# Attention inside a two-layer kernel: query and key parts copied from SBUF to SBUF, rows of the maxima placed by TensorE and ScalarE

## Chip, cores and metric

The kernel runs on the 8 cores of one Trainium2 chip. Each batch of the two has four cores, and each core computes a quarter of its queries. The time is the device time of the slowest core, in microseconds.

## What is computed

Two layers on x of shape (2, 1024, 256): a state-space mixer with a gated feed-forward part beside it, then causal attention with a quantised linear part beside it. The change touches the attention alone:

```python
def _L1_attn_ref(x, W_qkv, b_qkv, W_out, b_out):
    h, e = 16, 16
    qkv = x @ W_qkv.T + b_qkv
    q, k, v = jnp.split(qkv, 3, axis=-1)          # each reshaped to (b, l, h, e)
    scores = jnp.einsum('bqhe,bkhe->bhqk', q, k) * (1.0 / jnp.sqrt(jnp.float32(e)))
    scores = jnp.where(causal[None, None], scores, -jnp.inf)
    attn = jax.nn.softmax(scores, axis=-1)
    out = jnp.einsum('bhqk,bkhe->bqhe', attn, v).reshape(b, l, d)
    return out @ W_out.T + b_out
x = x + _L1_attn_ref(xn, ...) + _L1_ffn_ref(xn, ...)
```

## The kernel before

The program is written engine by engine, with semaphores set by hand; instructions of one engine run in the order in which they are issued. The sequence is worked off in two spans of 512 tokens (`SPANS`, index s or T). A core has 128 queries of each span.

Queries and keys are held as sums of three bf16 parts. `project_qk` (TensorE) fills a tile, `take_qk` (ScalarE) writes part 0, `split_qk` (VectorE) the rest, `second_part` (ScalarE) part 1, and `third_part` (VectorE in the first span, GpSimd in the second) part 2. The tiles are idx 0 (queries of all heads), 1 (keys of heads 0 to 7) and 2 (keys of heads 8 to 15). All parts lie in `arena_a` (the view `qkp`).

For the scores each part has to stand on given partitions: a stack of six blocks of 16 rows (`BLOCKS`, pairs of a query part and a key part whose products are summed), 96 rows in all, for every head. `qst[T]` is the stack of the queries (tensors `h` and `arena_d`), `kst[s]` that of the keys (`arena_a` and `arena_b`). The block of SyncE issues the DMAs one after another: `store_qk` writes each part to DRAM (`q_d`, `k_d`: 6 DMAs for the queries, 3 for each half of the keys), `load_q` and `load_k` wait for these stores to land and read the stack back in three runs of 48, 32 and 16 rows. That is 21 DMAs in a span.

Attention takes two passes. In the first (`scores_for_max`, steps "look") TensorE makes the scores of a head and VectorE takes the row maximum (`maximum`). `split_max` cuts the negated maxima of a batch of heads into three bf16 parts (`mparts`, 128 queries on partitions). There are six batches: heads 0 to 7 and 8 to 15 of T = 0, and then four heads at a time of T = 1. Step "max" puts them into the stack as rows 96 to 98, against three rows of ones in `kst`, so that the second pass (`scores_less_max`, steps "scores") gets the scores less the maximum from one product: `turn_max` (TensorE) transposes them into `bank_t`, `take_max` (VectorE) copies them to `nm`, and `store_max` (SyncE) moves them by DMA into `qst`. `scores_less_max` waits for that DMA (`m_loaded`). `exponentials` (ScalarE), `values` (TensorE) and the sums of each group of four heads follow; `gather_sums` and `spread_sums` use `bank_t` as well, in the order of the list `turns`.

The order of the work is a list. `AFTER_NORM` and `AFTER_NORM_WORK` hold the steps behind the last layer norm, and `attention_steps` the rest. On TensorE, before:

```python
AFTER_NORM = (
    ...
    + [("look", 0, 6), ("look", 0, 7), ("second", 1, 1), ("k", 1, 2)]
    + [("v", 1, 4), ("max", 1, 0), ("second", 1, 2), ("v", 1, 5)])
```

and then look 8, v 6, look 9, look 10, v 7, looks 11 and 12, residual 0, look 13, scores 0, looks 14 and 15, split 1, scores 1, looks 0 and 1 of T = 1, scores 2, look 2, max 1, scores 3, values 0 and so on. Scores 0 to 2 are group 0 of T = 0, 3 to 5 group 1, 6 to 8 group 2. Lines of the profile: 1786 first-pass scores, 1344 and 1346 maxima, 1357 to 1364 `split_max`, 1808 `turn_max`, 1377 `take_max`, 759 `store_max`, 768 and 772 `store_qk`, 739 `load_rows`, 1973 and 1981 second-pass scores, 1176 `exponentials`, 2001 `values`, 1943 `gather_sums`, 1950 `spread_sums`, 1184 `take_sums`, 1798 and 1014 value tiles (TensorE, ScalarE), 1022 `second_part`, 1332 `split_qk`.

Of the kernel before, what the change touches and what calls it, by code (L numbers as in the profile page):

```python
# [24 lines left out]
P = 128  # L25
# [19 lines left out]
RUNS = [(0, 3), (3, 2), (5, 1)]  # L45
# [19 lines left out]

def queries(T, kt):

    first = QB * (kt % TT) if kt // TT == T else 0
    return first, QS - first


def maximum_steps():

    def look(part, gr):
        return [("look", part, HG * gr + h) for h in range(HG)]

    steps = look(0, 2) + look(0, 3) + [("split", 1)]
    for gr in range(GROUPS):
        steps += look(1, gr) + look(2, gr) + [("split", 2 + gr)]
    for n in range(1, 2 + GROUPS):  # L80
        steps.insert(min(steps.index(("split", n)) + 1 + MAX_DELAY, len(steps)), ("max", n))
    return steps


def attention_steps():
# [3 lines left out]
    def some_looks(count, now):  # L89

        while looks and (count or looks[0][0] != "look"):
            count -= looks[0][0] == "look"
            step = looks.pop(0)
            if step == ("max", 1 + GROUPS):
                due.append((now + 2, step))
            else:
                steps.append(step)
# [94 lines left out]
def build(nc, u, W_in, conv_w, conv_b, dt_bias, A_log, D_param, norm_w, W_out0, w_gate_up, w_proj,  # L192
          W_qkv, b_qk, b_v, W_out1, b_out1, w_ffn, b_ffn, gamma, beta, own, unseen1, unseen2, out):

    with ExitStack() as ctx:
# [101 lines left out]
        nm = sb("nm", [MROWS * AH, 2, P], BF16)  # L297
# [21 lines left out]
        k_d = nc.dram_tensor("k_d", [AH, 3 * AD, L], BF16).ap()  # L319
        q_d = nc.dram_tensor("q_d", [AH, 3 * AD, QN], BF16).ap()  # L320
# [276 lines left out]
def one_sequence(nc, m):  # L597
# [30 lines left out]
    q1_ready, q2_ready, q3_ready, qk_stored = (  # L628
        sem("q1_ready"), sem("q2_ready"), sem("q3_ready"), [sem(f"qk_stored{k}") for k in range(3)])
# [5 lines left out]
    m_loaded = [sem(f"m_loaded{n}") for n in range(2 + GROUPS)]  # L635
# [52 lines left out]
    turns = [("max", 0)] + [step for step in STEPS if step[0] in ("max", "gather", "spread")]  # L688
# [25 lines left out]
    with nc.Block() as block:  # L714

        @block.sync
        def _(sp):
# [17 lines left out]
            def load_rows(dst, src, cols, heads, loaded, from_end):  # L735

                for first, count in RUNS:
                    rows = slice(AD * (3 - count), 3 * AD) if from_end else slice(0, AD * count)
                    sp.dma_start(dst[AD * first:AD * (first + count), heads, :],  # L739
                                 src[heads, rows, cols].rearrange("h a t -> a h t")).then_inc(loaded, 16)  # L740

            def load_q(s):

                if s:
                    evacuated(sp, layer0_done)
                sp.wait_ge(qk_stored[0], 16 * 6 * (s + 1))
                load_rows(g.qst[s], g.q_d, slice(QS * s, QS * (s + 1)), slice(0, AH), q_loaded[s], False)

            def load_k(s, f):

                sp.wait_ge(qk_stored[1 + f], 16 * 3 * (s + 1))
                load_rows(g.kst[s], g.k_d, slice(SPAN * s, SPAN * (s + 1)), slice(AH // 2 * f, AH // 2 * (f + 1)),
                          k_loaded[s][f], True)

            def store_max(n):

                T, heads = batch(n)
                bank_t_read(sp, "max", n)
                sp.dma_start(g.qst[T][KROWS:KROWS + MROWS, heads.start:heads.stop, :],
                             g.nm[0:MROWS * len(heads), n % 2, :]).then_inc(m_loaded[n], 16)  # L760

            def store_qk(s, idx):

                k_cols, q_cols = slice(SPAN * s, SPAN * (s + 1)), slice(QS * s, QS * (s + 1))
                for part, ready in enumerate((q1_ready, q2_ready, q3_ready)):
                    sp.wait_ge(ready, 3 * s + idx + 1)
                    if idx:
                        sp.dma_start(g.k_d[AH // 2 * (idx - 1):AH // 2 * idx, AD * (2 - part):AD * (3 - part), k_cols],
                                     qkp(g, idx, part)).then_inc(qk_stored[idx], 16)
                    else:  # L770
                        for f in range(2):
                            sp.dma_start(g.q_d[AH // 2 * f:AH // 2 * (f + 1), AD * part:AD * (part + 1), q_cols],
                                         qkp(g, idx, part)[:, QS * f:QS * (f + 1)]).then_inc(qk_stored[idx], 16)

            for s in range(SPANS):
# [3 lines left out]
                store_qk(s, 0)  # L779
                store_qk(s, 1)  # L780
                if s == 0:
# [4 lines left out]
                load_q(s)  # L786
                if s:
# [120 lines left out]
        def _(act):  # L908
# [115 lines left out]
            def take_qk(s, idx):  # L1024
# [3 lines left out]
                if s:  # L1028
                    act.wait_ge(qk_stored[idx], 16 * (3 if idx else 6) * s)
# [4 lines left out]
                else:  # L1034
# [5 lines left out]
                    "v": lambda _, t: take_values(t)}  # L1040
# [145 lines left out]
            for what, *_, n in STEPS:  # L1186
                if what == "scores":
                    exponentials(n)
                if what == "sums":
                    take_sums(n)  # L1190
                if what == "v":
                    take_values(n)
# [3 lines left out]
        def _(dve):  # L1196
# [152 lines left out]
            def split_max(n):  # L1349
# [5 lines left out]
                if n >= 2:  # L1355
                    bank_t_full(dve, "max", n - 2)
# [13 lines left out]

            def take_max(n):

                rows = MROWS * len(batch(n)[1])
                bank_t_full(dve, "max", n)
                if n >= 2:
                    dve.wait_ge(m_loaded[n - 2], 16)
                nc.vector.tensor_copy(g.nm[0:rows, n % 2, :], bank_t[:, :].bitcast(BF16)[0:rows, 0:P]).then_inc(bt_read, 1)
# [42 lines left out]
            def late_apply(part):  # L1420
# [3 lines left out]
                for i in LAST_TILES[part]:  # L1424
# [7 lines left out]
                    "max": lambda _, n: take_max(n), "proj": add_projected}  # L1432
# [226 lines left out]
            for what, *part, n in STEPS:  # L1659
# [5 lines left out]
                if what == "max":  # L1665
                    take_max(n)
# [11 lines left out]
        def _(pe):  # L1678
# [101 lines left out]
            def scores_for_max(part, h):  # L1780
# [3 lines left out]
                pe.wait_ge(q_loaded[T], 16 * len(RUNS))  # L1784
                pe.wait_ge(k_loaded[s][h // (AH // 2)], 16 * len(RUNS))
                nc.tensor.matmul(bank_of(tile), g.qst[T][0:KROWS, h, :], g.kst[s][0:KROWS, h, :],  # L1786
# [16 lines left out]
            def turn_max(n):  # L1803

                rows = MROWS * len(batch(n)[1])
                bank_t_free(pe, "max", n)
                pe.wait_ge(m_split, 4 * (n + 1))
                nc.tensor.transpose(bank_t[:, :].bitcast(BF16)[0:rows, 0:P], g.mparts[:, n % 2, 0:rows],
                                    g.identb[:, :]).then_inc(bt_full, 1)
# [7 lines left out]
                    "v": lambda _, t: value_tile(t), "max": lambda _, n: turn_max(n)}  # L1817
# [136 lines left out]
            def scores_less_max(n):  # L1954
# [7 lines left out]
                pe.wait_ge(m_loaded[2 + gr if T else gr // 2], 16)  # L1962
# [6 lines left out]
                for kt in tiles:  # L1969
                    q0, nq = queries(T, kt)  # L1970
                    for h in range(HG):
# [3 lines left out]
                                                g.qst[T][0:KROWS + MROWS, head, q0:QS], start=(kt == tiles[0] and h == 0),  # L1975
# [156 lines left out]
```

## Time and profile before

| | |
|---|---|
| three runs | 276.55, 279.0 and 290.94 us; median 279.0 us |
| the profiled execution | 277.18 us, of which the slowest core's span is 275.5 us |
| spans of the eight cores | 267.4 to 275.5 us |
| busy in the slowest core's span | TensorE 222.4 us (81%), VectorE 208.3 us (76%), ScalarE 170.5 us (62%), GpSimd 60.9 us (22%) |
| DMA | 19.45 MB in 17579 packets; HBM read 16.84 MB, written 2.26 MB |

The profile shows core 1, the slowest. Times within it count from its first instruction. The first pass of attention begins near 193 us, the second near 215 us, and the rest of the program is attention. A share of busy time is a mean over stages with different limits, so a stage is read from its own rows. In a timeline row the bracket says how long the engine sat idle and what released it.

### The profile page before, as it was taken

The page shows a single profiled execution, that of the slowest core. Times are in us where ns is not written, and L with a number is a line of the kernel's source. Part 1 is how long each engine was busy: PE and PEld are TensorE (multiplying, and loading weights), DVE is VectorE, ACT ScalarE, POOL GpSimd, SP SyncE. Part 2 cuts the span into 40 slices and gives each one's busy share as a digit, 9 for nine tenths or more (in the row PEclk, how much of TensorE's full clock was granted, in tenths as well). Part 3 has the DMA queues.
Part 4 walks back from the last instruction along what each step waited for, and adds up shares of the span by engine and source line. Part 5 has one row for each costly group of instructions (what it writes and reads, how often), then busy time and mean ns, then how long its engine had stood idle before and what let it go on. Part 6 is the DMA issues. An engine that isn't in the chain of part 4 may idle for free. (4 is left out here: it accounts for less than half of the span.)

```text
span 275.5 us, 4951 instructions; the slowest of 8 cores (267.4 to 275.5 us)
## 1 busy us (share of the span) xinstructions
PE 222.4 (81%) x1712; PEld 138.8 (50%) x1712; DVE 208.3 (76%) x430; ACT 170.5 (62%) x332; POOL 60.9 (22%) x69
## 2 busy tenths in 40 slices
PE   0281879597869996999796699999797739989994
PEld 0130334343435584874345487888655426645662
DVE  0889989976999999796589998977558855986101
ACT  1188969999999991634987989301344312434661
POOL 3400050001220046321034004784934000000000
PEclk9997879989999998899999869999869986999999
DMA  6989650100001012020000200286705760000000
GB/s 158 287 298 310 132 158 5 67 12 0 0 2 76 26 58 76 0 76 2 0 1 4 77 0 12 57 161 143 139 21 123 173 116 2 3 4 1 23 2 21
DMA packets 17579, 19.45 MB, mean 71 GB/s; under 512 B 7378, under 2 KB 15378, under 8 KB 17298
## 3 DMA queue, kind: packets, MB, share of 16 engines
q1 hardware_dynamic: 17554, 19.13, 26.2%
q8 instruction: 14, 0.23, 0.3%
q14 instruction: 11, 0.09, 0.1%
HBM read 16.84 MB, written 2.26 MB: 69 GB/s over the span
## 5 line engine op out<-in xcount | busy, mean ns | idle before, releaser
L1701 PE MATMUL mm<-xnT,win 128*128 128x512 f32 x80 | 38.9, 633 | 0.0
L1722 PE MATMUL mm<-xparts,wguT 128*128 128x512 f16 x128 | 29.9, 393 | 3.3 <-ACT zs_mem L1078 3.2
L1701 PEld LDWEIGHTS mm<-xnT,win 128*128 128x128 f32 x80 | 15.5, 200 | 17.6 <-issue 16.2
L1346 DVE CUSTOM_DVE_ANT_0 hacc<-mm,mask 128x512 bf16<-128x512 f32 x30 | 19.7, 687 | 5.9 <-PE mm L1786 5.9
L1722 PEld LDWEIGHTS mm<-xparts,wguT 128*128 128x128 bf16 x128 | 12.7, 100 | 19.8 <-issue 6.1
L918 ACT ACTIVATE arena_b<-arena_b,dtok 128x128 f32<-128x128 f32 x64 | 21.0, 395 | 0.0
L812 POOL TENSOR_TENSOR hacc<-hacc,hsq 128x512 f32<-128x512 f32 x6 | 8.7, 1444 | 51.7 <-ACT hsq L1118 44.8
L1553 DVE TENSOR_TENSOR h<-hsil,mm 128x512 f32<-128x512 f32 x16 | 10.9, 683 | 9.9 <-ACT hsil L1125 7.2
L1682 PE MATMUL mm<-identf,xn 128*128 128x128 f32 x32 | 5.8, 319 | 14.2 <-DVE xn L593 12.2
L824 POOL TENSOR_TENSOR arena_d<-arena_d 128x256 f32<-128x256 f32 x7 | 6.4, 913 | 46.1 <-ACT arena_d L1142 45.9
L2001 PE MATMUL bank_s<-xs_mem,arena_c 128*32 128x128 f32 (+3 forms) x384 | 15.9, 260 | 0.0
L1176 ACT ACTIVATE xs_mem<-bank_g 128x512 f32<-128x512 f32 (+1 forms) x14 | 8.0, 568 | 12.8 <-PE bank_g L1981 11.0
L1734 PE MATMUL mm<-wpT,arena_c 128*128 128x256 bf16 x128 | 15.2, 275 | 0.0
L1772 PE MATMUL mm<-wo,arena_b 128*128 128x256 f32 x64 | 15.1, 384 | 0.0
L1637 DVE RECIPROCAL zs_mem<-bank_t 128x4 f32<-128x4 f32 x8 | 1.4, 181 | 17.0 <-PE bank_t L1943 17.0
L1235 DVE SCALAR_TENSOR_TENSOR arena_a<-arena_a,cw 128x512 f32<-128x512 f32 x18 | 13.7, 765 | 0.5
L1734 PEld LDWEIGHTS mm<-wpT,arena_c 128*128 128x128 f16 x128 | 12.4, 99 | 2.0 <-issue 0.5
L1901 PE MATMUL bank_s<-arena_d 128*128 128x512 f32 x16 | 9.3, 664 | 5.1 <-DVE arena_d L1535 2.6
L1176 ACT ACTIVATE xs_mem<-bank_y 128x512 f32<-128x512 f32 (+1 forms) x13 | 7.6, 581 | 9.2 <-PE bank_y L1981 6.7
L1919 PE MATMUL bank_y<-arena_b,arena_d 128*64 128x128 f32 x112 | 12.9, 288 | 0.0
L1176 ACT ACTIVATE xs_mem<-mm 128x512 f32<-128x512 f32 (+1 forms) x13 | 6.7, 517 | 9.4 <-PE mm L1981 7.3
L1772 PEld LDWEIGHTS mm<-wo,arena_b 128*128 128x128 f32 x64 | 11.7, 190 | 1.4
(253 smaller groups left out, 589.9 us busy)
## 6 DMA issues: line engine op xcount, KB each, us to landing
arena_b<-acum_d SPq DMA_DIRECT2D x8, 512.0 KB, 3.7
arena_c<-in_w_gate_up SPq DMA_DIRECT2D x2, 1024.0 KB, 12.1
k_d<-arena_a SPq DMA_DIRECT2D x12, 128.0 KB
win<-in_W_in SPq DMA_DIRECT2D x1, 1288.0 KB, 14.7
x<-in_u SPq DMA_DIRECT2D x2, 512.0 KB, 7.3
arena_a<-in_w_proj SPq DMA_DIRECT2D x1, 1024.0 KB, 16.9
xd_mem<-in_W_out SPq DMA_DIRECT2D x2, 512.0 KB, 8.3
wqkvT<-in_W_qkv SPq DMA_DIRECT2D x1, 768.0 KB, 10.6
```

What stands on the lines that cost most here:

```text
L918: nc.scalar.activation(g.decay[c % 2][:, h, :], g.bca[c % 2][:, h, :], ACT.Relu, scale=-1.0, bias=g.dtok[:, cc, h:h + 1]).then_inc(decay_r ...
L1176: nc.scalar.activation(g.prob[n % NPROB][:, 0:width], score_banks[n % 3][:, 0:width], ACT.Exp, scale=1.0 / 4.0).then_inc(exp_done, 1)
L1235: nc.vector.scalar_tensor_tensor(out=g.cv[:, i, :], in0=g.raw[s % 2][:, i, w:w + SPAN], scalar=g.cw[:, i, w:w + 1], in1=g.cv[:, i, :], op0 ...
L1346: nc.vector.tensor_tensor_reduce(junk, bank_of(tile), g.mask1[:, :], 1.0, NEG, ALU.add, ALU.max, col).then_inc(dve_read, 1)
L1553: nc.vector.tensor_tensor(g.h32[:, hn % 3, :], g.hsil[:, hn % 2, :], bank_of(("up", s, j)), ALU.mult).then_inc(dve_read, 1)
L1701: last = nc.tensor.matmul(bank_of(tile)[0:cols, :], g.win[:, k, c0:c0 + cols], g.xnT[:, k, :], start=(k == 0), stop=(k == KD - 1))
L1722: last = nc.tensor.matmul(bank_of(tile), g.wguT[:, k, col:col + P], part[:, k, :], start=(k == 0 and part is g.xhi), stop=(k == KD - 1 and ...
L1734: last = nc.tensor.matmul(bank_of(tile)[:, 0:D], part[:, j, cols], g.wpT[:, j, :], start=(j == 0 and part is g.hhi), stop=(j == NJ - 1 and ...
L1772: last = nc.tensor.matmul(bank_of(tile)[:, 0:D], g.yf[:, i2, P * i:P * (i + 1)], g.wo0[:, i2, :], start=(i2 == 0), stop=(i2 == NZ - 1))
L1901: nc.tensor.matmul(bank_s[:, :], g.btok[:, :], g.xw[:, :], start=True, stop=True).then_inc(s_full, 1)
L1919: last = nc.tensor.matmul(dst, g.state[:, (c - 1) % 2, HD * h:HD * (h + 1)], g.edec[c % 2][:, h, :], start=False, stop=True)
L2001: last = nc.tensor.matmul(bank_s[VW * h:VW * (h + 1), QS * (c % TT) + q0:QS * (c % TT + 1)], g.vext[:, kt, HG * gr + h, :], prob[:, h, at: ...
```

## The change

The DRAM tensors and `nm` go. Each part is copied by DMA straight from `arena_a` into each block that needs it, once it is there: 6 DMAs for the queries and 6 for each half of the keys, 18 in a span, each onto 16 partitions. For that the host orders the rows of `W_qkv` and its bias by row and then head, and the queries lie in `qst` in the order of `q_place`. The maxima's rows are made by four products of three columns for each group of four heads, which land on partitions 96 to 98 of `bank_t`; ScalarE copies them into `qst`. There are eight such steps in place of six, and the first two, for groups 0 and 1, stand together at the end of `AFTER_NORM`.

```diff
+def q_place(head):
+    return 2 * (head % (AH // 2)) + head // (AH // 2)
+def placements(n):
+    return [2 * n, 2 * n + 1] if n < 2 else [n + 2]
...
     for n in range(1, 2 + GROUPS):
-        steps.insert(min(steps.index(("split", n)) + 1 + MAX_DELAY, len(steps)), ("max", n))
+        at = min(steps.index(("split", n)) + 1 + MAX_DELAY, len(steps))
+        steps[at:at] = [("max", p) for p in placements(n)]
...
-    + [("v", 1, 4), ("max", 1, 0), ("second", 1, 2), ("v", 1, 5)])
+    + [("v", 1, 4), ("second", 1, 2), ("v", 1, 5)] + [("max", 1, p) for p in placements(0)])
...
-    + [("look", 0, 6), ("look", 0, 7), ("split", 0, 0), ("k", 1, 2), ("max", 1, 0)])
+    + [("look", 0, 6), ("look", 0, 7), ("split", 0, 0), ("k", 1, 2)])
...
+            def stack_q(s):
+                for part in range(3):
+                    sp.wait_ge(part_ready[part], 3 * s + 1)
+                    for block, (of_q, _) in enumerate(BLOCKS):
+                        if of_q == part:
+                            sp.dma_start(g.qst[s][AD * block:AD * (block + 1), :, :],
+                                         qkp(g, 0, part)[:, 0:2 * QS]).then_inc(q_loaded[s], 16)
+            def stack_k(s, f):
+                for part in range(3):
+                    sp.wait_ge(part_ready[part], 3 * s + f + 2)
+                    for block, (_, of_k) in enumerate(BLOCKS):
+                        if of_k == part:
+                            sp.dma_start(g.kst[s][AD * block:AD * (block + 1), AH // 2 * f:AH // 2 * (f + 1), :],
+                                         qkp(g, 1 + f, part)).then_inc(k_loaded[s][f], 16)
             for s in range(SPANS):
                 if s:
                     sp.wait_ge(yv_ready, NZ * NT)
                     sp.dma_start(g.wo1T[:, :, :].rearrange("p g n -> p (g n)"), g.W_out1).then_inc(wo1_loaded, 16)
-                store_qk(s, 0)
-                store_qk(s, 1)
-                if s == 0:
+                    evacuated(sp, layer0_done)
+                else:
                     sp.wait_ge(xs_ready, NXC * SPANS)
...
-                load_q(s)
-                if s:
-                    store_max(0)
-                load_k(s, 0)
-                store_qk(s, 2)
-                load_k(s, 1)
-            for n in range(1, 2 + GROUPS):
-                store_max(n)
+                stack_q(s)
+                stack_k(s, 0)
+                stack_k(s, 1)
...
+            def take_max(p):                      # ScalarE; VectorE's take_max(n) is removed
+                T, gr = divmod(p, GROUPS)
+                places = slice(q_place(HG * gr), q_place(HG * gr + HG - 1) + 1, 2)
+                bank_t_full(act, "max", p)
+                nc.scalar.copy(g.qst[T][KROWS:KROWS + MROWS, places, :],
+                               bank_t[KROWS:KROWS + MROWS, :].rearrange("p (h q) -> p h q", h=HG)).then_inc(bt_read, 1)
...
                 if n >= 2:
-                    bank_t_full(dve, "max", n - 2)
+                    bank_t_full(dve, "max", placements(n - 2)[-1])
...
-            def turn_max(n):
+            def turn_max(p):
+                n = p // 2 if p < 4 else p - 2
+                count = len(batch(n)[1])
+                bank_t_free(pe, "max", p)
                 pe.wait_ge(m_split, 4 * (n + 1))
-                nc.tensor.transpose(bank_t[:, :].bitcast(BF16)[0:rows, 0:P], g.mparts[:, n % 2, 0:rows],
-                                    g.identb[:, :]).then_inc(bt_full, 1)
+                for h in range(HG):
+                    col = HG * placements(n).index(p) + h
+                    last = nc.tensor.matmul(bank_t[KROWS:KROWS + MROWS, QS * h:QS * (h + 1)],
+                                            g.mparts[:, n % 2, col:MROWS * count:count], g.identb[:, :], start=True, stop=True)
+                last.then_inc(bt_full, 1)
...
-                pe.wait_ge(m_loaded[2 + gr if T else gr // 2], 16)
+                bank_t_read(pe, "max", GROUPS * T + gr)
```

## Rows read from the trace of the kernel before

**Rows 1.** Spans and mean granted TensorE clock of the cores.
```profile
core 0: 267.5 us, clock 0.940
core 1: 275.5 us, clock 0.932
core 2: 274.3 us, clock 0.928
core 4: 267.4 us, clock 0.958
```

**Rows 2.** Waits, 180 us on, core 1: us in total, times, longest.
```profile
PE bank_g L1973 <- DMA h<-nm: 4.2, 1, 4.2
PE bank_t L1808 <- DVE mparts L1364: 1.5, 1, 1.5
```

**Rows 3.** The same view, core 2, from 185 us.
```profile
PE bank_g L1973 <- DMA h<-nm: 2.7, 1, 2.7
```

**Rows 4.** Timeline of SyncE's DMA issues, core 1: start, us, line.
```profile
202.63 3.80 SPq L772 DMA_DIRECT2D q_d<-arena_a  x6
212.19 1.46 SPq L739 DMA_DIRECT2D arena_b<-k_d  x3
213.69 1.92 SPq L768 DMA_DIRECT2D k_d<-arena_a  x3
220.88 1.32 SPq L739 DMA_DIRECT2D arena_b<-k_d  x3
222.25 0.77 SPq L759 DMA_DIRECT2D h<-nm  x1
```

**Rows 5.** Chain that ended last, core 1: start, us, what.
```profile
215.00 5.87 DMA k_d<-arena_a
222.25 5.03 DMA h<-nm
```

**Rows 6.** Timeline, core 1, around the first "max".
```profile
209.87 0.23 PE L1808 MATMUL bank_t<-identb,mparts 128*24 128x128 bf16 x1 [1.49 <-DVE mparts L1364]
210.03 1.13 PE L1798 MATMUL bank_y<-wqkvT,xparts 128*128 128x256 f32 x4
210.52 0.62 ACT L1022 CAST arena_a<-hsq 128x512 bf16<-128x512 f32 x1 [1.68 <-DVE hsq L1332]
210.99 0.38 PE L1786 MATMUL mm<-arena_a,h 96*128 96x512 bf16 x1
211.25 0.37 ACT L1014 COPY arena_c<-bank_y 128x256 f32<-128x256 f32 x1
```

**Rows 7.** Timeline, core 1, from the second "max" to the stall.
```profile
219.33 0.23 PE L1808 MATMUL bank_t<-identb,mparts 128*24 128x128 bf16 x1
219.49 0.40 PE L1973 MATMUL bank_g<-h,arena_a 99*128 99x128 bf16 x4
219.98 0.60 ACT L1176 ACTIVATE xs_mem<-bank_g 128x512 f32<-128x512 f32 x1 [1.40 <-PE bank_g L1981]
220.46 0.38 PE L1786 MATMUL mm<-arena_b,arena_d 96*128 96x512 bf16 x1
227.33 0.61 PE L1973 MATMUL bank_g<-h,arena_a 99*128 99x128 bf16 x4 [4.17 <-DMA h<-nm]
```

**Rows 8.** Stretches: us, PE busy (x), PEclk, DMA share, GB/s; three of core 1, one of core 0.
```profile
225.00:226.00 1.00, 0.00 (x0) 0.50 0.93 174
230.00:231.00 1.00, 1.00 (x22) 0.50 0.00 0
232.00:233.00 1.00, 1.00 (x9) 1.00 0.00 0
212.00:224.00 12.00, 11.52 (x118) 0.50 0.33 67
```

**Rows 9.** Timeline: second-pass scores at core 4's stall, core 0's, then core 0's first "max".
```profile
219.73 0.40 PE L1973 MATMUL bank_g<-h,arena_a 99*128 99x128 bf16 x4 [1.71 <-DMA h<-nm]
218.25 0.61 PE L1973 MATMUL bank_g<-h,arena_a 99*128 99x128 bf16 x4 [0.48 <-DMA h<-nm]
202.27 0.23 PE L1808 MATMUL bank_t<-identb,mparts 128*24 128x128 bf16 x1 [1.23 <-DVE mparts L1364]
```

**Rows 10.** Timeline: `gather_sums` of group 1 on cores 1, 4 and 0.
```profile
233.79 0.33 PE L1943 MATMUL bank_t<-ends,zs_mem 128*128 128x4 f32 x2
225.77 0.33 PE L1943 MATMUL bank_t<-ends,zs_mem 128*128 128x4 f32 x2
225.82 0.33 PE L1943 MATMUL bank_t<-ends,zs_mem 128*128 128x4 f32 x2
```

**Rows 11.** Timeline, core 1, around the "max" of T = 1, groups 1 and 3.
```profile
239.38 0.22 PE L1808 MATMUL bank_t<-identb,mparts 128*12 128x128 bf16 x1 [0.29 <-DVE zs_mem L1637]
...
240.08 0.42 PE L1950 MATMUL bank_t<-identf,zs_mem 128*32 128x128 f32 x8
252.84 0.22 PE L1808 MATMUL bank_t<-identb,mparts 128*12 128x128 bf16 x1
253.57 0.38 PE L1943 MATMUL bank_t<-ends,zs_mem 128*128 128x4 f32 x2
```

**Rows 12.** Instructions of three lines, core 1: duration ns min/median/max, first and last start.
```profile
L1377 DVE COPY nm<-bank_t x6: 201/202/213, 210.4 to 253.1; 12x128 bf16<-12x128 bf16 x4, 24x128 bf16<-24x128 bf16 x2
L772 SPq DMA_DIRECT2D q_d<-arena_a x12: 571/596/727, 164.2 to 205.8; - x12
L759 SPq DMA_DIRECT2D h<-nm x2: 769/788/806, 211.3 to 222.2; - x2
```

More of the change, by code:

```diff
@@ L44 @@
 BLOCKS = [(0, 2), (1, 1), (2, 0), (0, 1), (1, 0), (0, 0)]
-RUNS = [(0, 3), (3, 2), (5, 1)]
 KROWS = len(BLOCKS) * AD
@@ L93, in some_looks @@
             step = looks.pop(0)
-            if step == ("max", 1 + GROUPS):
+            if step == ("max", placements(1 + GROUPS)[0]):
                 due.append((now + 2, step))
@@ L627, in one_sequence @@
     yss_full, yss_var, yss_rstd = sem("yss_full"), sem("yss_var"), sem("yss_rstd")
-    q1_ready, q2_ready, q3_ready, qk_stored = (
-        sem("q1_ready"), sem("q2_ready"), sem("q3_ready"), [sem(f"qk_stored{k}") for k in range(3)])
+    q1_ready, q2_ready, q3_ready = sem("q1_ready"), sem("q2_ready"), sem("q3_ready")
     v_const, v_full, v_read = sem("v_const"), sem("v_full"), sem("v_read")
@@ L634, in one_sequence @@
     k_loaded = [[sem(f"k_loaded{s}_{f}") for f in range(2)] for s in range(SPANS)]
-    m_loaded = [sem(f"m_loaded{n}") for n in range(2 + GROUPS)]
     max_joined = sem("max_joined")
@@ L685, in h_made @@
         evacuated(engine, ("up", hn // NJ, hn % NJ))
-    turns = [("max", 0)] + [step for step in STEPS if step[0] in ("max", "gather", "spread")]
+    turns = [("max", p) for p in placements(0)] + [step for step in STEPS if step[0] in ("max", "gather", "spread")]
     def bank_t_full(engine, what, n):
@@ L734, in _ @@
                         bca_loaded[c % 2], 16)
[L735 to L742, printed above, removed]
-                if s:
-                    evacuated(sp, layer0_done)
-                sp.wait_ge(qk_stored[0], 16 * 6 * (s + 1))
-                load_rows(g.qst[s], g.q_d, slice(QS * s, QS * (s + 1)), slice(0, AH), q_loaded[s], False)
@@ L749, in load_k @@
[L749 to L773, printed above, removed]
+            part_ready = (q1_ready, q2_ready, q3_ready)
@@ L1028, in take_qk @@
                 if s:
-                    act.wait_ge(qk_stored[idx], 16 * (3 if idx else 6) * s)
+                    act.wait_ge(k_loaded[0][idx - 1] if idx else q_loaded[0], 16 * len(BLOCKS))
                 if idx == 0:
@@ L1190, in _ @@
                     take_sums(n)
+                if what == "max":
+                    take_max(n)
                 if what == "v":
@@ L1369, in split_first @@
                 split_max(n)
[L1371 to L1377, printed above, removed]
             def layer_norm1():
@@ L1431, in _ @@
                     "third": lambda s, i: third_part(3 * s + i), "look": maximum, "split": split_first,
-                    "max": lambda _, n: take_max(n), "proj": add_projected}
+                    "proj": add_projected}
             def by_token(s):
@@ L1664, in _ @@
                     split_max(n)
-                if what == "max":
-                    take_max(n)
                 if what == "look":
@@ L1816, in _ @@
                     "proj": project_hidden, "mix": mix,
-                    "v": lambda _, t: value_tile(t), "max": lambda _, n: turn_max(n)}
+                    "v": lambda _, t: value_tile(t), "max": lambda _, p: turn_max(p)}
             def sum_partitions(acc, at, done):
@@ L1974, in scores_less_max @@
                                                 g.kst[kt // TT][0:KROWS + MROWS, head, P * (kt % TT):P * (kt % TT + 1)],
-                                                g.qst[T][0:KROWS + MROWS, head, q0:QS], start=(kt == tiles[0] and h == 0),
+                                                g.qst[T][0:KROWS + MROWS, q_place(head), q0:QS], start=(kt == tiles[0] and h == 0),
                                                 stop=(kt == tiles[-1] and h == HG - 1 and kt // TT < T))
@@ L2084, in by_chunk_head, with row_by_row @@
         return wide.reshape(P, 1)
+    def row_by_row(v):
+        return _np.asarray(v).reshape(-1, AH // 2, AD).transpose(0, 2, 1).reshape(-1)
+    to_rows = _np.concatenate([row_by_row(_np.arange(2 * D)), _np.arange(2 * D, 3 * D)])
     laid = {
```

18 lines of the change are left out of this document (6 added, 12 removed).

## The prediction

> **What bounds the kernel now.** I first read the spans of the cores, as the time is that of the slowest. They lie 8 us apart, core 1 at 275.5 us and core 2 at 274.3 us [rows 1]. The slowest core's gain does not count beyond the point where core 2 takes over, so both are worked out.
>
> Then the waits of core 1's second half: TensorE's longest in one piece is 4.2 us, for the DMA that moves the maxima of heads 8 to 15 into the query stack [rows 2]; on core 2 it is 2.7 us [rows 3]. SyncE's queue and the chain of waits say why it is late. The maxima were in `bank_t` soon after 219.33 [rows 7], but their DMA was issued at 222.25, behind the loads of the second half of the keys, which waited until 220.88 for stores to DRAM issued from 213.69 on [rows 4]; these took 5.87 us to land, and the small DMA itself 5.03 us [rows 5]. At 227.33 TensorE goes on [rows 7]. This DRAM round trip with the queue behind it is what the change takes out. No other transfer of the stacks shows as a wait: span 0 has none, so earlier copies there buy nothing.
>
> **The change part by part, core 1.**
>
> *The stall.* Gone with its cause: -4.2 us. While it lasts TensorE's granted clock falls to 0.50 (1.2 GHz), and it is back at 1.00 by 232 [rows 8]. From the scores at the stall to `gather_sums` of group 1 core 1 needs 233.79 - 227.33 = 6.5 us, core 4, at full clock there, 225.77 - 219.73 = 6.0 [rows 9, 10]: -0.4 us.
>
> *The first pair of placements.* VectorE's split ends just before 209.87, and TensorE, idle for 1.5 us [rows 2], transposes; a value tile follows, and first-pass head 8 at 210.99 [rows 6]. Now the value tile comes first and fills that idle time, and then two placements follow each other through one bank: the second may not start until ScalarE has read the first. ScalarE's copy is queued behind `second_part` (210.52 to 211.14) and the evacuation of the value tile (0.37 us) [rows 6], so it starts at 211.5. No row shows it; the nearest are the exponential of 128x512 out of PSUM (0.60 us [rows 7]) and the copy of 128x256 (0.37 us [rows 6]). I take 0.60, as the free size is 512. At 212.1 the second placement starts. Its four products of 128 columns I put at 0.23 us: at least the 0.16 us from one transpose's start to the next work (219.33 to 219.49 [rows 7]), at most the spread of sums, 0.42 us for eight [rows 11]. Head 8 starts at 212.4 in place of 210.99: +1.4 us. Behind it VectorE waits for heads 8 to 15 and so for TensorE, so all of it stays.
>
> *The second pair* stands in one place of the list, ahead of scores 3. One hand-over to ScalarE and back lies open: 0.23 + 0.60 us and some 0.1 us of pipeline, with the second four products 1.1 to 1.2, less the 0.16 us that the transpose took: +1.0 us. Unlike the first, a part could hide, as VectorE works on the look-ahead of two banks.
>
> *The four single ones.* Each costs TensorE 0.07 us more than a transpose: +0.3 us. ScalarE's copy holds `bank_t` longer. Behind the one at 239.38 `spread_sums` starts at 240.08 [rows 11]; the copy would end at 240.35: +0.3 us. At 252.84 the copy queues behind an exponential and ahead of the copy of the sums, for which `gather_sums` at 253.57 waits [rows 11]: +0.6 us. The exponentials behind these copies are delayed as well, but have three score units of slack.
>
> *VectorE* loses six copies of 0.20 us [rows 12]. Most lie beside a wait of it for TensorE; I count -0.2 us, between 0 and -1.2.
>
> *The direct copies.* Issue: 18 a span at the 0.60 us of a store or the 0.79 us of the SBUF-to-SBUF DMA of `nm` [rows 12], so 11 to 14 us of SyncE. In span 1, from 202.63 [rows 4], the queries are issued by 207.4, the first half of the keys by 212 and the second by 217 at the latest. The first is wanted when heads of T = 1 begin, and the first keys of span 1 at 220.46 [rows 7], then at 222.9. What they move is 0.39, 0.79 and 0.79 MB. The loads of before moved the same 0.79 MB in three DMAs with stores among them, issued from 212.19 and wanted by 220.46; 174 GB/s ran in one such stretch [rows 8]. At that rate 1.18 MB need 7 us, and the deadline allows 18 us with 2 us for landing, 65 GB/s. So I cost them at nothing; the cover is TensorE's and VectorE's work on T = 0. Nothing else stands behind SyncE's queue but the load of `W_out1`, now earlier, and the stores of the result.
>
> Each copy writes 16 partitions only, and none of before's rows times such a transfer alone. The Trainium skill, "SBUF — State Buffer", section "Door 1: The DMA port swizzle", says that a transfer reaches only the ports of its partitions and that 16 partitions reach four of sixteen, about 109 GB/s. By it an estimate is 11 us for those 1.18 MB, which would still be in time, and it would only shrink the margin; no row of before shows such a limit.
>
> **Sum, core 1:** -4.2 - 0.4 + 1.4 + 1.0 + 0.3 + 0.3 + 0.6 - 0.2 = -1.2, so 274.3 us. **Core 2**, with the same terms and its stall of 2.7 us: +0.3, so 274.6 us. Core 2 becomes the slowest, and the span falls by 0.9 us. With the 1.7 us that lie around the span in the profiled execution (277.2 us) I expect **276.3 us**. The median of the three runs shown is 279.0 us; the other runs are 276.55 and 290.94, so single executions differ by more than my sum, and I keep to the profiled one.
>
> **Rivals.**
>
> *A, the hand-overs hide.* If ScalarE's copies fall into time in which TensorE waits for VectorE anyway, only the gains and the 0.3 us stay: core 1 270.9 us, core 2 274.3 - 2.7 - 0.4 + 0.3 - 0.2 = 271.3 us, in all 273.0 us. For it speaks that VectorE is the busier engine there; against it, that the first copy waits for ScalarE's own queue.
>
> *B, the clock falls in the new gap.* TensorE now has 2 us without work at 210, where before it had 1.5 us earlier on. Core 0 ran at 0.50 from 212 to 224 [rows 8]. From its first "max" to readiness for the scores of group 2 it took 218.25 - 0.48 - 202.27 = 15.5 us, against 227.33 - 4.17 - 209.87 = 13.3 us on core 1 [rows 6, 7, 9]: 2.2 us more, and to `gather_sums` 7.6 us instead of 6.0 [rows 9, 10]. That gives 278.5 to 280.1 us. For it: most cores have such a stretch somewhere; against: core 1 kept its clock after an idle time of 1.5 us.
>
> *C, the direct copies are late (the slower side).* Below 65 GB/s the keys of span 1 land after 222.9 and the first pass stops. At 45 GB/s 1.18 MB need 26 us, landing near 231, 8 us late: with the other terms 284 us. It decides only at about a third of the rate in the rows, so it is unlikely.
>
> **Chances.** Forecast 0.50, A 0.19, B 0.20, C 0.06, anything else 0.05, half of it on each side. The range leaves out C and the rest and reaches from A to the top of B, with 0.5 us for execution scatter: 272.5 to 280.6 us. Two per cent is 5.5 us, about what a measurement of this kernel can tell from no change. Faster by more, under 271.7 us, wants A and something I do not see: 0.05. Slower by more, over 282.7 us, is C and a rest: 0.08. Within: 0.87.
>
> **What would show it.** Right: no wait for a DMA at the first scores of group 2; head 8 of the first pass 2.5 us behind the first placement; two placements near 220 with a wait for ScalarE between; the late `gather_sums` behind ScalarE; a ScalarE copy of 0.6 us, eight times; no granted clock of 0.50 near 225 to 231. Wrong: first-pass products waiting for DMA (C), a clock of 0.50 from 212 on (B), VectorE busy without a gap from 211 to 224 (A), or another core that becomes the slowest for reasons before 200 us, which this sum does not look at.

## The result

| | before | after |
|---|---|---|
| median of four runs each | 277.77 us | 281.84 us |
| all runs | 276.25 to 290.94 us | 280.39 to 288.91 us |
| ratio, 95% interval | | 1.0179 [1.0121, 1.0237] |
| the profiled execution, span of its slowest core | 277.2, 275.5 us | 280.5, 278.8 us |

The change makes the kernel some 4 us slower: the interval lies wholly above 1. Forecast were 276.3 us and a range up to 280.6 us. In some executions of every kernel here the cores of one die, or of both, show a lower granted clock and take longer; medians and ranges are of all runs, and ratios and core means (the mean of the eight spans) leave those executions out. The page of the profile after:

```profile
span 278.8 us, 4990 instructions; the slowest of 8 cores (271.7 to 278.8 us)
...
HBM read 12.91 MB, written 0.29 MB: 47 GB/s over the span
```

The DRAM round trip is gone: 2.26 MB of HBM writes became 0.29 MB, and no wait for a DMA stands at the second-pass scores on any core. The view of the cores, to be held against [rows 1]:

```profile
core 0: 271.7 us, clock 0.953
core 1: 272.6 us, clock 0.937
core 2: 277.0 us, clock 0.938
...
core 4: 278.8 us, clock 0.908
```

Cores 4 and 5 of this execution show a mean granted clock of 0.81 and 0.80 from 232 to 278 us, where the other six have 1.00 for nearly all of it. Cores 4 and 5 of `e4` below show 0.81 as well; no run says why. Stages are read on the other six.

**By stages.** The program from the first "max" on is cut at marks that each core's trace has: the first "max" product, residual 0, `gather_sums` of group 0, `gather_sums` of group 1, the end. A further stage ahead of these runs from the first product that picks out the core's own tokens (near 193 us) to the first "max". Means in us:

| | to the first "max" | to residual 0 | to gather 0 | to gather 1 | to the end | sum of the last four |
|---|---|---|---|---|---|---|
| before, 8 cores | 11.7 | 4.3 | 12.7 | 6.5 | 41.7 | 65.2 |
| after, 6 cores | 11.2 | 7.1 | 12.5 | 6.5 | 42.9 | 68.9 |

So +3.7 us in the stages that the change touches, +2.8 in the first and +1.2 in the last. This is one profiled execution of each kernel. (The first column is near 10.3, 11.6 or 13.3 us on every core of every kernel here, of which more below.)

The first pair on core 0, to be compared with [rows 6]; then the second pair, where before had one transpose [rows 7]:

```profile
204.84 0.39 PE L1790 MATMUL bank_t<-identb,mparts 128*3 128x128 bf16 x4 [0.53 <-DVE mparts L1353]
205.50 0.62 ACT L1001 CAST arena_a<-hsq 128x512 bf16<-128x512 f32 x1 [1.58 <-DVE hsq L1321]
206.02 0.36 ACT L993 COPY arena_c<-bank_y 128x256 f32<-128x256 f32 x1
206.41 0.58 ACT L1026 CAST h<-bank_t 3x512 bf16<-3x512 f32 x1
207.04 0.39 PE L1790 MATMUL bank_t<-identb,mparts 128*3 128x128 bf16 x4 [1.81 <-ACT h L1026]
207.36 0.39 PE L1765 MATMUL mm<-arena_a,h 96*128 96x512 bf16 x1
...
217.11 0.39 PE L1790 MATMUL bank_t<-identb,mparts 128*3 128x128 bf16 x4
217.54 0.58 ACT L1026 CAST h<-bank_t 3x512 bf16<-3x512 f32 x1 [1.18 <-PE bank_t L1790]
218.17 0.39 PE L1790 MATMUL bank_t<-identb,mparts 128*3 128x128 bf16 x4 [0.67 <-ACT h L1026]
```

ScalarE's queue holds the first copy until 206.41, as the prediction said; head 8 of the first pass starts 207.36 - 204.84 = 2.52 us behind the first placement. The granted clock of the same core is in the stretches (us, PE busy, PEclk, DMA share, GB/s), and then that of core 1:

```profile
206.00:208.00 2.00, 0.96 (x7) 1.00 1.13 130
208.00:212.00 4.00, 4.00 (x15) 0.57 1.13 119
212.00:218.00 6.00, 4.14 (x43) 1.00 0.72 78
218.00:225.00 7.00, 6.68 (x87) 0.76 0.01 2
```

```profile
203.00:209.00 6.00, 4.19 (x16) 0.72 1.14 124
215.00:230.00 15.00, 14.33 (x145) 0.54 0.00 1
```

Within 2 us of the end of the idle time of 1.81 us the clock falls to 1.2 GHz, on core 0 for most of the 4 us from 208 on (mean 0.57), and so it does on all others. On all eight it falls again near the second pair, on core 1 from 215 on, and stays low for 3 to 14 us.

The direct copies' queue on core 0 (all keys of span 1 issued by 210.4), their rows, and TensorE's waits in this half:

```profile
198.79 3.77 SPq L748 DMA_DIRECT2D arena_d<-arena_a  x6
202.60 7.76 SPq L757 DMA_DIRECT2D arena_b<-arena_a  x12
```

```profile
L757 SPq DMA_DIRECT2D arena_b<-arena_a x12: 599/608/615, 202.6 to 209.8; - x12
DMA to landing us min/median/max: 3.2/5.6/7.8
```

```profile
PE bank_t L1790 <- ACT h L1026: 2.5, 2, 1.8
PE bank_t L1926 <- ACT zs_mem L1171: 1.5, 4, 0.6
```

### The profile page after: what moved, and what is told of

The parts are those of the page before. It is cut to its first block and busy times, and to the rows that moved or that the text cites. A ratio compares the mean times of both kernels' runs of the same rounds, so it can differ in the third digit from the quotient of the medians.

```text
span 278.8 us, 4990 instructions; the slowest of 8 cores (271.7 to 278.8 us)
## 1 busy us (share of the span) xinstructions
PE 229.3 (82%) x1737; PEld 142.4 (51%) x1738; DVE 207.9 (75%) x424; ACT 174.9 (63%) x340; POOL 59.4 (21%) x69
## 5 line engine op out<-in xcount | busy, mean ns | idle before, releaser
L1701 PE MATMUL mm<-xparts,wguT 128*128 128x512 f16 x128 | 28.5, 379 | 3.3 <-ACT zs_mem L1065 3.2
L1984 PE MATMUL bank_s<-xs_mem,arena_c 128*32 128x128 f32 (+3 forms) x384 | 18.2, 289 | 0.0
L803 POOL TENSOR_TENSOR arena_d<-arena_d 128x256 f32<-128x256 f32 x7 | 7.6, 1083 | 45.1 <-ACT arena_d L1129 45.1
L1661 PE MATMUL mm<-identf,xn 128*128 128x128 f32 x32 | 6.6, 355 | 12.7 <-DVE xn L600 10.7
L1333 DVE TENSOR_REDUCE mx<-mm 128x1 f32<-128x512 f32 x16 | 10.6, 687 | 4.0 <-PE mm L1765 4.0
L1751 PEld LDWEIGHTS mm<-wo,arena_b 128*128 128x128 f32 x64 | 11.7, 190 | 1.4
L1468 DVE TENSOR_TENSOR arena_c<-h,arena_c 128x512 f16<-128x512 f32 x16 | 12.4, 774 | 0.0
```

Of the source, the lines that this page charges most:

```text
L1333: nc.vector.tensor_reduce(col, bank_of(tile), AX.X, ALU.max).then_inc(dve_read, 1)
L1701: last = nc.tensor.matmul(bank_of(tile), g.wguT[:, k, col:col + P], part[:, k, :], start=(k == 0 and part is g.xhi), stop=(k == KD - 1 and ...
L1751: last = nc.tensor.matmul(bank_of(tile)[:, 0:D], g.yf[:, i2, P * i:P * (i + 1)], g.wo0[:, i2, :], start=(i2 == 0), stop=(i2 == NZ - 1))
L1984: last = nc.tensor.matmul(bank_s[VW * h:VW * (h + 1), QS * (c % TT) + q0:QS * (c % TT + 1)], g.vext[:, kt, HG * gr + h, :], prob[:, h, at: ...
```

## The experiments

In all of them the time is compared with the kernel before on the same chip; but not all of them ran on one chip (before had 277 to 278 us on each), so between chips ratios are compared, and core means only by their distance from that of before.

### Each half of the change alone

`e1_copies_only` is after with the maxima's way of before: one transpose, VectorE's copy to `nm`, a DMA into `qst`.

```diff
-                for h in range(HG):
-                    ... nc.tensor.matmul(bank_t[KROWS:KROWS + MROWS, QS * h:QS * (h + 1)], ...)
+                nc.tensor.transpose(bank_t[:, :].bitcast(BF16)[0:rows, 0:P], g.mparts[:, n % 2, 0:rows], g.identb[:, :])
@@ SyncE, span s
                 stack_k(s, 0)
+                if s:
+                    store_max(0)
                 stack_k(s, 1)
+            for n in range(1, 2 + GROUPS):
+                store_max(n)
```

> Only the direct copies of the changed kernel; the maxima go by transpose, VectorE and a small DMA as before, the first of these DMAs queued between the two halves of the keys. Theory G (the new gap: TensorE waits for ScalarE between two placements and the clock falls after it): the costs lie in the placements, so this one has the gain alone, no wait for a DMA at the scores of group 2, and 274 to 276.5 us. Theory H (the hand-overs alone, without the clock): the same. Rival D (the direct copies themselves cost, by slow landing or by what they disturb): 279 us or more.

Median 277.04 us (271.52 to 280.28, four runs) beside 277.27 for before, above the 274 to 276.5 us that were expected. The scatter was too large for an interval, and the kernel was run again, as below.

`e2_maxima_only` is before, with its DRAM round trip, and the placements and ScalarE's copies of after.

> Only the new placement of the maxima; queries and keys go through DRAM as before. Theories G and H: 280 to 282 us as the changed kernel, since the stall behind the queue is gone here as well and all the costs are in; first placement to the residual products 7.1 us against 4.3 before. Rival D: 274 to 276 us.

280.29 us, ratio 1.0072 [1.0004, 1.0141], core mean 273.5 beside 271.8 us. The median is in the expected range, but by the ratio the loss is smaller than expected: 280 to 282 us would be 1.010 to 1.017 of before's 277.27. Its stages are those of after: 7.1 us to residual 0 on six cores, 42.9 us in the last, and on core 0 the same wait:

```profile
PE bank_t L1803 <- ACT h L1039: 2.5, 2, 1.8
```

In the profiled execution the four stages take 68.7 us in the mean, as in after (68.9). That the ratio of after is a per cent higher is thus not explained by these stages; the two intervals just overlap. Cores 3 and 5 of this execution kept the full clock behind the same wait, and there the first stage is 5.7 us. Core 3:

```profile
205.27 0.39 PE L1803 MATMUL bank_t<-identb,mparts 128*3 128x128 bf16 x4 [1.81 <-ACT h L1039]
```

`e6_copies_again` is the same kernel as the first, with more executions.

> The direct copies alone once more, since the first runs gave no interval. Theories G and H: 274 to 276 us, a ratio under 1; mean span over the cores 269 to 270.5 us against 271.8 before. Rival D: 277 us or more.

271.54 us, ratio **0.9807 [0.9757, 0.9858]**, core mean 268.0 beside 273.0 us: better than was expected. The direct copies are a gain by themselves, and a rival by which they cost time falls. Core 3, whose clock stays full here, shows the stages without stall or clock loss, 4.3, 9.1, 5.0 and 41.6 us:

```profile
208.42 0.23 PE L1800 MATMUL bank_t<-identb,mparts 128*24 128x128 bf16 x1 [1.49 <-DVE mparts L1356]
212.73 0.64 PE L2002 MATMUL mm<-x,sel 128*32 128x256 f32 x8
...
221.82 0.34 PE L1935 MATMUL bank_t<-ends,zs_mem 128*128 128x4 f32 x2
...
226.85 0.33 PE L1935 MATMUL bank_t<-ends,zs_mem 128*128 128x4 f32 x2
```

Its SyncE issues the small DMA of the first batch at 209.18, between the halves of the keys, and that of the second at 218.84, behind nothing, where [rows 4] have it behind 5.87 us of stores:

```profile
209.18 0.83 SPq L746 DMA_DIRECT2D h<-nm  x1
210.06 3.73 SPq L766 DMA_DIRECT2D arena_b<-arena_a  x6
218.84 0.75 SPq L746 DMA_DIRECT2D h<-nm  x1
```

So the loss is in the maxima's new way, which costs more than the direct copies gain.

### Is it the gap?

`e3_fill_gap` is after, with seven products of 512 columns into a bank that nobody reads between the first two placements. They take nothing from the wait but its idleness; the second placement still waits for ScalarE.

```diff
+                if p == 1:
+                    for _ in range(FILL):          # FILL = 7
+                        nc.tensor.matmul(bank_s[:, :], g.identb[0:KROWS, :], g.kst[0][0:KROWS, 0, :], start=True, stop=True)
```

> The changed kernel with seven products of 512 columns, whose result nobody reads, on TensorE between the first two placements, where it waits for ScalarE for 1.8 us. Theory G: the clock stays at 1.00 after it, first placement to residual 5.7 us instead of 7.1, and 1.4 to 3 us less than the changed kernel, 279 us or less. Theory H: no gain, 281 to 283 us.

The first stage is 5.7 us on all cores in place of 7.1, as on the two cores of `e2` that kept their clock: 1.4 us of it was the clock. Core mean 272.7 us, beside 271.8 for before. The slowest core's time hardly moved, though: 280.33 us, ratio 1.0137 [1.0055, 1.0218], where 279 or less was expected, and the interval overlaps that of after. In the profile it is set by core 4 (278.5 us), which lost before the gap (13.3 us to its first "max") and again behind it, 12.7 and 7.4 us in the two middle stages.

`e7_fill_more` adds three such products between the placements of the second pair and four ahead of the first-pass scores of head 2 of T = 1.

> The version with products that nobody reads in the first gap, with three more of them between the third and fourth placement and four more ahead of first-pass head 2 of T = 1, where TensorE waits for VectorE. Theory G: on the cores whose clock fell at 216 to 232 it falls later or not, and the mean span over the cores is 0.5 to 1.5 us under that of the version with one filled gap (272.7 us). Theory H: equal or up to 1 us longer.

275.05 us, ratio 0.9915 [0.9876, 0.9954], core mean 270.4 us beside 273.0 for before: 2.6 us under before, where `e3` was 0.8 us over it, and so more than was expected. From 205 to 262 us the clock is at 2.4 GHz on all eight cores. The stages are 5.7, 10.3, 5.2 and 42.9 us. Core 1:

```profile
207.68 0.39 PE L1797 MATMUL bank_t<-identb,mparts 128*3 128x128 bf16 x4 [0.56 <-DVE mparts L1354]
208.00 1.68 PE L1792 MATMUL bank_s<-arena_a,identb 96*128 96x512 bf16 x7
209.88 0.39 PE L1797 MATMUL bank_t<-identb,mparts 128*3 128x128 bf16 x4 [0.20 <-ACT h L1027]
213.40 0.64 PE L2000 MATMUL mm<-x,sel 128*32 128x256 f32 x8
...
223.72 0.33 PE L1933 MATMUL bank_t<-ends,zs_mem 128*128 128x4 f32 x2
...
228.91 0.33 PE L1933 MATMUL bank_t<-ends,zs_mem 128*128 128x4 f32 x2
```

The change as it stands is thus faster than before once TensorE is kept at work in three places, with 14 products that compute nothing that is used.

### Is it the pairs?

`e4_apart` puts work between the two placements of a pair, so that nobody waits for ScalarE's copy.

```diff
-        steps[at:at] = [("max", p) for p in placements(n)]
+        for k, p in enumerate(placements(n)):
+            steps.insert(at + 3 * k, ("max", p))
...
-    steps = look(0, 2) + look(0, 3) + [("split", 1)]
+    steps = look(0, 2)[:1] + [("max", 1)] + look(0, 2)[1:] + look(0, 3) + [("split", 1)]
...
-    + [("v", 1, 4), ("second", 1, 2), ("v", 1, 5)] + [("max", 1, p) for p in placements(0)])
+    + [("v", 1, 4), ("max", 1, 0), ("second", 1, 2), ("v", 1, 5)])
```

> The changed kernel with the placements of one batch set apart: the first where the transpose was before, the second behind first-pass head 8, the third and fourth with other steps between. Theory G: no wait of 1.8 us, the clock stays, and 275 to 277.5 us. Theory H: 2.4 us less than the changed kernel, 279 to 280 us, with the clock still falling near 209 and 218. Rival D: 281 us or more.

276.77 us, ratio 1.0019 [0.9974, 1.0063], core mean 270.9 us. The stages at full clock are 5.0, 9.6, 5.2 and 42.9 us: the second placement stands behind head 8 and waits for nothing. Behind it the clock holds on five cores of the profiled execution; core 7 falls later all the same (12.1 and 7.4 us in the two middle stages), and cores 4 and 5 stand at 0.81.

```profile
206.17 0.39 PE L1791 MATMUL bank_t<-identb,mparts 128*3 128x128 bf16 x4 [1.49 <-DVE mparts L1354]
206.49 1.13 PE L1778 MATMUL bank_y<-wqkvT,xparts 128*128 128x256 f32 x4
207.46 0.38 PE L1766 MATMUL mm<-arena_a,h 96*128 96x512 bf16 x1
207.77 0.39 PE L1791 MATMUL bank_t<-identb,mparts 128*3 128x128 bf16 x4
```

`e5_apart_late` besides moves two single placements of T = 1 to a later place, that of group 1 and the last one (group 3), so that nobody should wait for ScalarE's copy there.

```diff
-        at = min(steps.index(("split", n)) + 1 + MAX_DELAY, len(steps))
+        at = min(steps.index(("split", n)) + 1 + (MAX_DELAY + 2 if n == 3 else MAX_DELAY), len(steps))
...
-                due.append((now + 2, step))
+                due.append((now + 5, step))
```

> The version with the placements set apart, and two of the single placements later: that of group 1 of T = 1 behind spread_sums of group 2, that of group 3 three score units later, behind gather_sums and spread_sums of group 4. If the 1.1 us that the stretch from gather_sums of group 1 to the end has grown (42.8 against 41.7 us) is the wait for ScalarE's copy at these two, the stretch falls to 42.0 us or less and the time to 275 to 276 us. If it is TensorE's own work on the placements, it stays at 42.6 or more.

274.57 us, ratio 0.99 [0.9832, 0.9968], core mean 269.4 us beside 273.0 for before. At full clock the last stage takes 42.4 us, between the 42.0 us forecast for a wait and the 42.6 us forecast for work: the move took away 0.5 of its +1.2 us. Core 0's wait at `gather_sums`, 0.9 us in before, went down from the 1.5 us above to

```profile
PE bank_t L1927 <- ACT zs_mem L1172: 1.2, 4, 0.4
```

So 0.3 us of wait over that of before are left. The rest is TensorE's own work: the placement at 206.17 in `e4` keeps TensorE for 0.32 us (next start 206.49), the transpose of before for 0.16 us [rows 6], and the last stage has three placements, 0.5 us more. The clock still fell between 215 and 236 us on three of the eight cores, whose second stage took 12.1 us.

### The older gap

In before, `e4` and `e6` TensorE idles up to 1.5 us ahead of the first "max", and 1.5 us at the last token tile. `e8_copies_v_first` is `e6` with the value tile ahead of the first "max", as in after.

```diff
-    + [("v", 1, 4), ("max", 1, 0), ("second", 1, 2), ("v", 1, 5)])
+    + [("v", 1, 4), ("second", 1, 2), ("v", 1, 5), ("max", 1, 0)])
```

> Only the direct copies, as the first experiment, and the value tile 5 ahead of the first transpose on TensorE, where it waits 1.5 us for VectorE. First transpose to residual products falls from 4.3 to 3.3 us or less. Theory G: the shorter wait also spares the clock, and the time is 272 to 275 us. Theory H: 1 us less than the direct copies alone, 274 to 276 us.

277.56 us, ratio 0.9989 [0.9938, 1.004], core mean 271.0 us beside 273.0 for before. The first stage shrinks from 4.3 to 3.4 us as expected, but the time is worse than that of `e6`, and above both forecasts: 11.7 to 14.1 us follow in the next stage, where `e6` has 9.1 to 12.6. At the first second-pass scores core 2 waits 1.9 us. The profile names no releaser ("issue"); the scores wait there for the small DMA of the first batch, so that it comes too late is likely, not shown. Core 2 runs at half clock from 212 to 232:

```profile
PE bank_g L1965 <- issue: 1.9, 1, 1.9
```

```profile
212.00:220.00 8.00, 7.51 (x72) 0.50 0.41 45
220.00:232.00 12.00, 12.00 (x119) 0.50 0.01 2
```

`e9_copies_filled` is `e6` with unread products at the last token tile and ahead of the first "max", where TensorE waits up to 1.5 us, ahead of first-pass head 2 of T = 1, and ahead of the second "max".

```diff
+                        if tile == ("turn1", 1, 0) and i == TT - 1:
+                            keep_busy(6)          # ahead of the wait for the last token tile
...
+                if (part, h) == (1, 2):
+                    keep_busy(4)
...
+                if n < 2:
+                    keep_busy((6, 3)[n])          # ahead of turn_max
```

> The direct copies alone, with products that nobody reads in the waits of TensorE: six ahead of the last token tile of the second layer norm, six ahead of the first transpose of maxima, three ahead of the second, four ahead of first-pass head 2 of T = 1. Theory G: no granted clock of 0.50 between 190 and 232 us on most cores, own-token products to first transpose 10.3 us everywhere, and 267 to 270 us, about 0.97 of the kernel before. Theory H: as the direct copies alone, 0.98.

269.7 us, ratio **0.9751 [0.9698, 0.9804]**, core mean 266.2 us beside 271.9. The interval overlaps that of `e6`. The first "max" comes 10.3 us behind the core's own tokens on every core, where `e6` has 11.6 or 13.3, and of the fills only the one at the token tile stands ahead of that stretch:

```profile
191.75 1.46 PE L1679 MATMUL bank_s<-arena_a,identb 96*128 96x512 bf16 x6
193.39 0.77 PE L1674 MATMUL mm<-identf,xn 128*128 128x128 f32 x5 [0.18 <-DVE xn L1418]
```

Not all of the filling pays. The stage to gather 0 takes 10.6 us or more, on cores with the clock at 1.00 too, where `e6` at full clock has 9.1. On core 5 the three products ahead of the second "max" keep TensorE for 0.7 us, although nothing was waited for there, and 0.8 us are a wait at the first second-pass scores, as in `e8`; four cores of `e6` wait there too, 0.6 to 1.1 us.

`e10_apart_filled` is `e5` with these fills except the three products ahead of the second "max", 16 in all.

> The placements set apart and late, with products that nobody reads ahead of the last token tile, of the first placement and of first-pass head 2 of T = 1. Theory G: 269 to 272 us, and what is left over the filled direct copies is the work of the placements alone, 0.7 + 0.5 + 0.2 + 0.7 = 2.1 us. Theory H: as without the products, 0.99 of the kernel before.

269.85 us, ratio **0.9747 [0.9715, 0.978]**, core mean 266.6 us beside 271.9, clear of `e5` (0.99 [0.9832, 0.9968]); the stages on all eight cores are 10.3, 5.0, 9.6, 5.2 and 42.4 us, and core 0 holds its clock from 190 to 232:

```profile
190.00:232.00 42.00, 40.09 (x401) 1.00 0.35 48
```

`e11_before_filled` gives the fills of `e9` to the kernel before.

> The kernel before with the same products as in the filled direct copies; the wait for the DMA of the maxima stays. Theory G: own-token products to first transpose 10.3 us on all cores; the clock still falls after the DMA wait near 223; 2 to 4 us less than before in the mean over the cores, 273 to 276 us. Theory H: as before, within 0.5 us.

276.63 us, ratio 0.9947 [0.9911, 0.9983], core mean 270.5 us beside 271.9. So filling alone is worth half a per cent, not two and a half: the DMA wait remains, and the clock falls behind it. Core 1:

```profile
PE bank_g L1984 <- DMA h<-nm: 4.1, 1, 4.1
```

```profile
190.00:218.00 28.00, 26.99 (x191) 1.00 0.58 132
221.00:232.00 11.00, 9.70 (x87) 0.50 0.01 2
```

`e12_best` is `e10` with the value tile ahead of the first placement and two filling products there in place of six.

> The placements set apart, late and filled, and the value tile 5 ahead of the first placement, so that work takes the place of four of its six fill products. Theory G: the clock stays at 1.00 and first placement to residual products falls from 5.0 to 4.0 us; 268.5 to 269.5 us, 0.971 of the kernel before. Had the earlier gain of this move with the direct copies alone been lost to something other than the clock or the DMA of the maxima, it would be lost here as well: 269.9 us or more.

269.62 us (269.19 to 270.55), ratio **0.9749 [0.9712, 0.9785]**, core mean 265.9 us beside 272.4. The first stage is 4.4 us where 4.0 was expected, 0.5 us less than in `e10`; the time lies between the two forecasts, and its ratio is that of `e10`.

## Why the prediction was wrong

The changed stages at full clock and without stall take 60.1 us with before's work (`e6`, cores 3 and 5) and 64.1 us with after's (`e7`, all cores). That splits the +3.7 us, means over cores:

| | predicted | measured | how |
|---|---|---|---|
| hand-overs and work | +3.4 | +4.1 | 64.14 - 60.07 |
| stall | -4.2 (core 1), -2.7 (core 2) | -2.1 | waits of 0.5, 4.2, 2.7, 2.7, 1.7, 2.5, 0.2 and 2.4 us on cores 0 to 7 of before |
| clock | -0.4 | +1.8 | before loses 65.20 - 60.07 - 2.11 = 3.02, after 68.94 - 64.14 = 4.80 |

The clock's term is what remains when the other two are taken off, in one execution of each kernel. Between the profiles the core means differ by a little less (273.6 against 270.8 us), since after's cores took 0.5 us less on the way to their first "max" and started that part 0.5 us earlier.

*The stall* failed in its size. The cause named was right: with the stores gone the small DMA of `e6` waits for nothing, and in after there is none. But the price was read from the core with the longest stall, and the next from core 2. Both were the slowest in that execution because they had the stall and a late start besides: they reached their own tokens at 196 us, where the others had 192 to 194.5, and took 13.3 us from there to their first "max". Core 3 had the stall of 2.7 us too, and a span of 270.7 us. With the stall gone the slowest of after's six cores is again core 2, at 277.0 us, with the 13.3 us. A term that all cores have in full (+4.1 us) was set against one that is 2.1 us in the mean.

*The clock* failed in its sign. With a gain of 0.4 us in its place the other two terms make +1.6 us of the +3.7. The 0.4 us were read against core 4, taken to be at full clock. Its own trace has half clock in more than half of that stretch, so the yardstick was off as well: `e6` at full clock takes 5.3 us there (221.54 to 226.85 on core 3), not 6.0. Core 4 of before:

```profile
221.00:224.50 3.50, 3.50 (x45) 0.52 0.02 5
```

The gain was counted because a stall ends, and the fall in the new gap was left to rival B at 0.20, with the argument that core 1 had kept its clock after 1.5 us of idle time. B is what happened, on all cores: 1.4 us in the first stage alone (7.1 against 5.7 us), and then again at the second pair. B's price was 2.2 us plus 1.6, where after loses 4.8. That `e7` removes the falls by filling the waits shows that the waits bring them about. But not each time: before kept its clock for 9 us or more behind the waits of 1.2 to 1.5 us ahead of its first "max", on all cores, and two cores of `e2` behind the very wait of after. Which of the several waits brings which fall isn't settled: `e3` filled one of them, and five of its cores fell again later.

*The first pair*: 5.7 - 4.3 = +1.4 us, as predicted, with head 8 at 2.52 us for 2.53. *The second pair*: 10.3 - 9.1 = +1.2 us for +1.0; four products of a placement take 0.32 us, not 0.23, and there are two such placements. With the pairs apart (`e4`) +0.7 and +0.5 are left, so 0.7 us of each went with the wait.

*The four single ones*, predicted +0.3 for the work and +0.3 and +0.6 for the waits, gave +1.4 us together: +0.2 for the one ahead of gather 1 (5.2 against 5.0 us) and +1.2 for the three in the last stage. The split was off: a placement costs 0.16 us more than a transpose, not 0.07, so 0.6 for four, and the rest is waiting, of which `e5` took away 0.5. Hiding (rival A, 0.19) did not happen: the pairs' waits lie open. VectorE's -0.2 us is inside these differences, and no run measures it alone.

*ScalarE's copy*, taken as 0.60 us between 0.37 and 0.60, is 0.577 us in all eight:

```profile
L1026 ACT CAST h<-bank_t x4: 577/577/578, 206.4 to 218.6; 3x512 bf16<-3x512 f32 x4
L1026 ACT CAST arena_d<-bank_t x4: 577/577/577, 227.2 to 248.9; 3x512 bf16<-3x512 f32 x4
```

*The direct copies* cost nothing, as said, and rival C (0.06) did not come. Their issues take 0.61 us each, inside the bounds of 0.60 and 0.79. While they run alone the rate is 119 to 130 GB/s; by the threshold of 65 GB/s they are in time nearly twice over. The estimate from the Trainium skill, "SBUF — State Buffer", section "Door 1: The DMA port swizzle", about 109 GB/s for a transfer onto 16 partitions, is near. The trace has some 10 to 20% more, with several copies in flight onto different partitions, so no row here is that of one such transfer alone.

Of the signs listed at the end of the prediction these came: no DMA wait, head 8 at 2.5 us, the second pair's wait for ScalarE, eight copies of 0.6 us. The one that failed is the clock, at 0.50 behind 205 us on all cores, and it was on the list as the mark of B. So was a core that is the slowest for reasons before its first "max", which is core 2 here.

## What to carry to other kernels

Before trading a stall of one engine for a hand-over, price the stall as a mean over cores and the hand-over on all, since the slowest core of one profile is not the slowest of the next. A second use of one bank directly behind the first lies open for the reader's whole queue; one piece of other work between them took it away here (7.1 to 5.0 us, clock included). And an idle time of TensorE near 2 us can cost more than itself: look at the granted clock behind it, and try a few products that nobody reads in its place, but only where TensorE does wait (three of them cost `e9` 0.7 us where it did not).

## What was not expected of the hardware

- Products whose result nobody reads make the kernel faster. With 14 of them after goes from 1.018 to 0.992 of before, and with 16 `e5` goes from 0.990 to 0.975. With 19 the direct copies go from 0.981 to 0.975, where the intervals overlap. The clock is 1.00 from 190 to 232 us in `e10` on core 0, where the mean is 0.92 in `e6`:

```profile
190.00:232.00 42.00, 35.87 (x327) 0.92 0.35 48
```

- An idle time of 1.5 us at the last token tile precedes a loss of 1.3 or 3.0 us on most cores of every unfilled kernel (11.6 or 13.3 us to the first "max" in place of 10.3). A sum that starts at the first "max" doesn't see it. Core 1 of before and core 2 of after are among those that lost 3.0 us. But in `e6` the four such cores kept 2.4 GHz from there to 240 us, and with spans of 267.9 to 269.7 us they lie among the rest (266.0 to 271.5 us). Filled, all cores take 10.3 us, and the spans of one execution lie closer in `e10`, 265.5 to 267.8 us against 267.4 to 275.5 us before; in `e11`, which has the DMA wait, they do not (267.7 to 274.9 us).
- Not settled: why one and the same wait is followed by a loss of 0, 1.3 or 3.0 us on different cores.
